# Routing on raw rows with a mean correction, and normalised rows written by ScalarE

### What is the reference?

```python
def _layernorm(x, axis=-1, eps=1e-05):
    m = jnp.mean(x, axis=axis, keepdims=True)
    v = jnp.var(x, axis=axis, keepdims=True)
    return (x - m) / jnp.sqrt(v + eps)
...
    def _L0_ffn_ref(x, Wr, Wg, Wu, Wd):
        ...
        logits = jnp.einsum('bsh,he->bse', x, Wr)
        probs = jax.nn.softmax(logits, axis=-1)
        topk_w, topk_idx = jax.lax.top_k(probs, TOP_K)
        topk_w = topk_w / jnp.sum(topk_w, axis=-1, keepdims=True)
        ...
        gate = jax.nn.silu(jnp.einsum('th,ehi->tei', xf, Wg))
        hidden = gate * jnp.einsum('th,ehi->tei', xf, Wu)
        out = jnp.einsum('tei,eih,te->th', hidden, Wd, cw)
...
    x = x + 0.5 * _L0_ffn_ref(_layernorm(x, axis=-1), L0_ffn_Wr, L0_ffn_Wg, L0_ffn_Wu, L0_ffn_Wd)
    x = x + _L0_attn_ref(_layernorm(x, axis=-1), ...)
    x = x + 0.5 * _L0_ffn_ref(_layernorm(x, axis=-1), L0_ffn_Wr, L0_ffn_Wg, L0_ffn_Wu, L0_ffn_Wd)
```

### What was edited?

In both expert layers TensorE transposes the raw rows X instead of XN and multiplies them by Wr; VectorE subtracts the row's mean times the column sums of Wr (one product of ones with Wr) and chooses the experts on that, without dividing by the deviation. The reciprocal deviation is worked out after the choice, and scales the difference of the two top logits before the exponential. ScalarE writes 13 of the 16 tiles of XN as x times rstd plus a shift; GpSimd keeps the other three. XN goes to DRAM in two halves. ScalarE also makes the cast copies of the constants, which VectorE made before, and starts the loads of the constants and of Wr. GpSimd fills kslot and qslot ahead of its normalised tiles, not behind them. The warming products ahead of the logits go from 10 to 8 in the first layer, without the wait for the rows, and from 28 to none in the second. The layer normalisation ahead of the attention is left as it was. Hunks that only declare tiles and semaphores, or rename the semaphore of the rotary tables, are left out.

```diff
...
@@ -426,6 +427,74 @@
                     nc.vector.tensor_scalar(XN[:, i, :], X[:, i, :], mv[:, i, 0:1], rstd[:, i:i + 1],
                                             ALU.subtract, ALU.mult).then_inc(s.xn, 1)
 
+        RAW_BANK, SUM_BANK, XT_BANK = 6, 0, (4, 5)
+
+        def ffn_norm_vector(dve, s, x_ready, order=range(NT)):
+            for n, i in enumerate(order):
+                x_ready(n)
+                last = nc.vector.bn_stats(stats[:, i, :], X[:, i, :])
+            chain(dve, last)
+            for i in range(NT):
+                last = nc.vector.bn_aggr(mv[:, i, :], stats[:, i, :])
+            last.then_inc(s.ln.var, 1)
+            dve.wait_ge(s.ln.var, 1)
+            dve.wait_ge(s.logits, 1)
+            wsum = PS[:, SUM_BANK, 0:E]
+            chain(dve, nc.vector.tensor_tensor(tmpE[:, 0], bc(wsum.unsqueeze(1), [P, NT, E]), bc(mv[:, :, 0:1], [P, NT, E]), ALU.mult))
+            dve.wait_ge(s.logits, 2)
+            raw = PS[:, RAW_BANK, 0:NT * E].rearrange("p (i e) -> p i e", e=E)
+            chain(dve, nc.vector.tensor_tensor(L[:, :, :], raw, tmpE[:, 0], ALU.subtract))
+
+        def ffn_deviation_vector(dve, s):
+            nc.vector.tensor_scalar(var[:, :], mv[:, :, 1], LN_EPS, None, ALU.add)
+            dve.wait_ge(s.ln.sd, 1)
+            chain(dve, nc.vector.reciprocal(rstd[:, :], newt[:, :]))
+            chain(dve, nc.vector.tensor_tensor(newt[:, :], rstd[:, :], rstd[:, :], ALU.mult))
+            chain(dve, nc.vector.tensor_tensor(newt[:, :], newt[:, :], var[:, :], ALU.mult))
+            chain(dve, nc.vector.tensor_scalar(newt[:, :], newt[:, :], -0.5, 1.5, ALU.mult, ALU.add))
+            chain(dve, nc.vector.tensor_tensor(rstd[:, :], rstd[:, :], newt[:, :], ALU.mult))
+            nc.vector.scalar_tensor_tensor(shift[:, :], mv[:, :, 0], -1.0, rstd[:, :], ALU.mult, ALU.mult).then_inc(s.ln.rstd, 1)
+            nc.vector.tensor_tensor(wts[:, 1, :], wts[:, 1, :], rstd[:, :], ALU.mult).then_inc(s.top2, 1)
+
+        def ffn_norm_scalar(act, s, between=None):
+            for g in range(4):
+                act.wait_ge(s.ln.T, g + 1)
+                nc.scalar.copy(XNT[:, g * CH:(g + 1) * CH], PS[:, XT_BANK[g % 2], :]).then_inc(s.ln.xnT, 1)
+            act.wait_ge(s.ln.var, 1)
+            nc.scalar.activation(newt[:, :], mv[:, :, 1], ACT.Sqrt, bias=eps[:, :]).then_inc(s.ln.sd, 1)
+            if between:
+                between()
+            act.wait_ge(s.ln.rstd, 1)
+            for i in range(NT):
+                if i not in POOL_TILES:
+                    nc.scalar.activation(XN[:, i, :], X[:, i, :], ACT.Identity, bias=shift[:, i:i + 1], scale=rstd[:, i:i + 1]
+                                         ).then_inc(s.ln.xn, 1)
+
+        def ffn_logits_tensor(pe, s, wait_x, tiles):
+
+            def logits(g):
+                pe.wait_ge(s.ln.xnT, g + 1)
+                for k, i in enumerate(tiles(g)):
+                    last = nc.tensor.matmul(PS[:, RAW_BANK, i * E:(i + 1) * E], XNT[:, (4 * g + k) * P:(4 * g + k + 1) * P], Wr[:, :],
+                                            start=True, stop=True)
+                if g == 3:
+                    last.then_inc(s.logits, 1)
+
+            nc.tensor.matmul(PS[:, SUM_BANK, 0:E], c("ones"), Wr[:, :], start=True, stop=True).then_inc(s.logits, 1)
+            for g in range(4):
+                wait_x(g)
+                if g >= 2:
+                    pe.wait_ge(s.ln.xnT, g - 1)
+                for k, i in enumerate(tiles(g)):
+                    last = nc.tensor.transpose(PS[:, XT_BANK[g % 2], k * P:(k + 1) * P], X[:, i, :], ident)
+                last.then_inc(s.ln.T, 1)
+                if g >= 1:
+                    logits(g - 1)
+            logits(3)
+
         def layernorm_gpsimd(pool, s):
 
             pool.wait_ge(s.rstd, 1)
@@ -439,6 +508,15 @@
             for g in range(4):
                 act.wait_ge(s.T, g + 1)
                 nc.scalar.copy(XNT[:, g * CH:(g + 1) * CH], PS[:, g % 2, :]).then_inc(s.xnT, 1)
+
+        def cast_constants(act):
+            act.wait_ge(const_in, 16)
+            nc.scalar.copy(lower_b[:, :], c("lower"))
+            nc.scalar.copy(ones_b[:, :], c("ones")).then_inc(casts, 1)
+            nc.scalar.copy(hsum_b[:, :], c("hsum"))
+            nc.scalar.copy(token_h[:, :], c("token1"))
+            nc.scalar.copy(tile_h[:, :, :], bc(c("jstart").unsqueeze(2), [P, SLOT_TILES, K2 * NT]))
+            nc.scalar.copy(slot_h[:, :, :], bc(c("iota").unsqueeze(2), [P, P, K2 * NT])).then_inc(casts, 1)
 
         def keep_warm(count, bank=7):
 
@@ -468,10 +546,8 @@
 
         def route_vector(dve, s):
 
-            dve.wait_ge(s.logits, 1)
-            logits = PS[:, 2, 0:NT * E].rearrange("p (i e) -> p i e", e=E)
+            src = L[:, :, :]
             for k in range(K2):
-                src = (logits, L[:, :, :])[k]
                 chain(dve, nc.vector.tensor_reduce(top[:, k, :], src, AX.X, ALU.max))
                 chain(dve, nc.vector.tensor_tensor(tmpE[:, k], src, bc(top[:, k, :].unsqueeze(2), [P, NT, E]), ALU.is_equal))
 
@@ -480,9 +556,10 @@
                 chain(dve, nc.vector.tensor_tensor(pick[:, k], bc(c("emark").unsqueeze(1), [P, NT, E]),
                                                    bc(first[:, k, :].unsqueeze(2), [P, NT, E]), ALU.is_equal))
                 if k == 0:
-                    chain(dve, nc.vector.scalar_tensor_tensor(L[:, :, :], pick[:, 0], -3.0e38, logits, ALU.mult, ALU.add))
+                    chain(dve, nc.vector.scalar_tensor_tensor(L[:, :, :], pick[:, 0], -3.0e38, L[:, :, :], ALU.mult, ALU.add))
             nc.vector.tensor_tensor(both[:, :, :], pick[:, 0], pick[:, 1], ALU.add).then_inc(s.both, 1)
-            nc.vector.tensor_tensor(wts[:, 1, :], top[:, 1, :], top[:, 0, :], ALU.subtract).then_inc(s.top2, 1)
+            chain(dve, nc.vector.tensor_tensor(wts[:, 1, :], top[:, 1, :], top[:, 0, :], ALU.subtract))
+            ffn_deviation_vector(dve, s)
             dve.wait_ge(s.ranks, 1)
             chain(dve, nc.vector.tensor_reduce(tot[:, :], PS[:, 4, 0:NT * E].rearrange("p (i e) -> p e i", e=E), AX.X, ALU.add))
 
@@ -503,6 +580,7 @@
             chain(dve, nc.vector.tensor_scalar(place_h[:, 0, :], first_slot[:, :], -ROUND, None, ALU.add))
             nc.vector.tensor_tensor(place_h[:, 1, :], pos[:, :], place_h[:, 0, :], ALU.subtract)
             n = K2 * NT
+            dve.wait_ge(casts, 2)
             chain(dve, nc.vector.tensor_tensor(OA[:, :, :], tile_h[:, :, :], bc(place_h[:, 0:1, :], [P, SLOT_TILES, n]), ALU.is_equal))
             nc.vector.tensor_tensor(OA[:, :, :], OA[:, :, :], bc(token_h[:, :].unsqueeze(1), [P, SLOT_TILES, n]), ALU.mult)
             for g in range(K2):
@@ -539,17 +617,10 @@
             act.wait_ge(pads, 1)
             nc.scalar.activation(warm[:, :], warm[:, :], ACT.Silu)
 
-        def route_logits(pe, s, g):
-
-            pe.wait_ge(s.ln.xnT, g + 1)
-            for i in range(4 * g, 4 * g + 4):
-                last = nc.tensor.matmul(PS[:, 2, i * E:(i + 1) * E], XNT[:, i * P:(i + 1) * P], Wr[:, :], start=True, stop=True)
-            if g == 3:
-                last.then_inc(s.logits, 1)
-
         def route_tensor(pe, s):
 
             pe.wait_ge(s.both, 1)
+            pe.wait_ge(casts, 1)
             m = both[:, :, :].rearrange("p i e -> p (i e)")
             nc.tensor.matmul(PS[:, 4, 0:NT * E], ones_b[:, :], m, start=True, stop=True)
             nc.tensor.matmul(PS[:, 3, 0:NT * E], lower_b[:, :], m, start=True, stop=False)
@@ -719,7 +790,7 @@
                                              bounds_check=NO_ROW - 1, oob_is_err=False).then_inc(s.y_out[j % RING], 16)
 
             pool.wait_ge(s.idx, 1)
-            pool.wait_ge(s.xn_out, 16)
+            pool.wait_ge(s.xn_out, 32)
             for j in range(RING):
                 gather(j)
             pool.wait_ge(s.idx, 2)
@@ -741,9 +812,12 @@
             nc.gpsimd.memset(marker[:, :], 0.0).then_inc(s.y_done, 1)
 
         def ffn_sync(sp, s, f):
-            sp.wait_ge(s.ln.xn, NT - len(POOL_TILES))
-            sp.wait_ge(s.ln.xn4, len(POOL_TILES))
-            sp.dma_start(xn_dram[f].rearrange("(p i) d -> p i d", i=NT), XN[:, :, :]).then_inc(s.xn_out, 16)
+            rows = xn_dram[f].rearrange("(p i) d -> p i d", i=NT)
+            for half in (slice(0, NT // 2), slice(NT // 2, NT)):
+                by_pool = len([i for i in POOL_TILES if i < half.stop])
+                sp.wait_ge(s.ln.xn, half.stop - by_pool)
+                sp.wait_ge(s.ln.xn4, by_pool)
+                sp.dma_start(rows[:, half, :], XN[:, half, :]).then_inc(s.xn_out, 16)
             sp.wait_ge(s.y_done, 1)
 
             yv = y_dram[f].rearrange("(k p i) d -> p k i d", k=K2, i=NT)
...
@@ -1353,8 +1427,6 @@
         def _(sp):
             for q in range(4):
                 sp.dma_start(X[:, 4 * q:4 * q + 4, :], x_rows[:, 4 * q:4 * q + 4, :]).then_inc(x_in[q], 16)
-            sp.dma_start(cst[:, :], const).then_inc(const_in, 16)
```

(43 more changed lines are left out.)

### What did one profiled run look like?

One profiled execution on the slowest core, in us unless ns is written; L12 is line 12 of the kernel. 1 busy time (PEld: TensorE's weight loads), 2 busy tenths in 40 slices (PEclk: granted clock), 3 DMA queues, 4 the chain that ended last, 5 costly groups with the idle time before them and its releaser, 6 DMA issues.

```text
span 813.3 us, 14693 instructions
## 1 busy us (share of the span) xinstructions
PE 710.2 (87%) x4890; PEld 340.6 (42%) x4891; DVE 516.5 (64%) x720; ACT 559.2 (69%) x777; POOL 199.7 (25%) x198
## 2 busy tenths in 40 slices
PE   3499999497899999999999999999999994999980
PEld 1378888143222222222222222222222244788870
DVE  7754444678558766966696678668766956544433
ACT  1223333332799999999999999999999942333332
POOL 5057776356000000000000000000000000677772
PEclk9589999598799999999999999999999996999995
DMA  9511111315210110011001001100100001111114
GB/s 290 202 42 48 46 46 47 123 52 180 69 49 16 41 39 20 24 40 33 10 37 39 27 12 39 39 21 19 39 0 0 1 1 53 38 47 43 49 45 158
DMA packets 23444, 43.23 MB, mean 53 GB/s; under 512 B 4226, under 2 KB 15590, under 8 KB 21936
## 3 DMA queue, kind: packets, MB, share of 16 engines
q1 hardware_dynamic: 17872, 30.90, 11.5%
q0 software_dynamic: 4672, 9.06, 3.9%
q10 hardware_dynamic: 864, 2.82, 0.9%
HBM read 30.89 MB, written 12.32 MB: 53 GB/s over the span
## 4 chain that ended last, share of the span: by engine, by line
PE 56%; issue 13%; DVE 8%; ACT 8%; POOL 7%; DMA 6%; SPq 0%; ACTq 0%; DVEq 0%; POOLq 0%
PE PS L1179 25%; PE PS L1152 18%; ACT shared L1220 7%; POOL xg L713 5%; PE PS L596 3%; DMA xg<-xn_dram,idx 3%; POOL y_dram L718 3%; PE PS L840 3%; PE PS L605 2%; DVE XN L426 1%; DMA shared<-y_dram 1%; DVE X L771 1%; PE PS L546 1%; PE PS L459 1%; PE PS L447 1%
## 5 line engine op out<-in xcount | busy, mean ns | idle before, releaser
L1220 ACT ACTIVATE shared<-PS 128x1024 f32<-128x1024 f32 x480 | 443.5, 1110 | 4.7 <-PE PS L1152 3.4
L1179 PE MATMUL PS<-shared,vslot 128*32 128x512 f32 x1920 | 256.9, 608 | 0.1
L1152 PE MATMUL PS<-qslot,kslot 64*128 64x512 f32 x1024 | 204.8, 464 | 8.3 <-ACT shared L1220 7.6
L1152 PEld LDWEIGHTS PS<-qslot,kslot 64*128 64x128 f32 x1024 | 86.6, 185 | 250.7 <-ACT shared L1220 244.3
L433 POOL TENSOR_SCALAR XN<-X,mv,rstd 128x128 f32<-128x128 f32 x9 | 7.5, 842 | 484.5 <-DVE rstd L422 484.5
L596 PE MATMUL PS<-xgT,wcur 128*128 128x128 f32 x864 | 112.8, 280 | 5.7 <-DVE wcur L691 3.3
L1266 DVE SCALAR_TENSOR_TENSOR XNT<-XNT,cosT 128x2048 f32<-128x2048 f32 x48 | 110.0, 2292 | 1.6
L596 PEld LDWEIGHTS PS<-xgT,wcur 128*128 128x128 f32 x864 | 101.8, 191 | 14.4 <-issue 8.5
L684 DVE TENSOR_TENSOR hidT<-PS,sg 128x384 f32<-128x384 f32 x72 | 40.2, 558 | 101.4 <-PE PS L596 101.4
L713 POOL DMA_INDIRECT xg<-xn_dram,idx x74 | 73.6, 995 | 62.6 <-DVE idx L516 40.6
L1275 DVE STREAM_TRANSPOSE sg<-PS 128x512 f32<-128x512 f32 x16 | 11.5, 717 | 118.7 <-PE PS L1179 118.7
(11 more groups left out here) (157 smaller groups left out, 507.5 us busy)
## 6 DMA issues: line engine op xcount, KB each, us to landing
kslot<-k_dram SPq DMA_DIRECT2D x30, 256.0 KB
shared<-y_dram SPq DMA_DIRECT2D x16, 256.0 KB, 5.7
qslot<-q_dram SPq DMA_DIRECT2D x31, 128.0 KB
xn_dram<-XN SPq DMA_DIRECT2D x2, 1024.0 KB, 3.9
k_dram<-shared SPq DMA_DIRECT2D x4, 512.0 KB, 3.1
q_dram<-shared SPq DMA_DIRECT2D x8, 256.0 KB, 2.8
Wgu<-in_L_ffn_Wg SPq DMA_DIRECT2D x1, 1584.0 KB, 9.4
Wgu<-in_L_ffn_Wu SPq DMA_DIRECT2D x1, 1584.0 KB, 13.7
```

The costliest lines, as they stand in the source:

```text
L1152: last = nc.tensor.matmul(PS[:, TAKE * (t % BUFS) + j, :], kslot[rows, r, kt * P:(kt + 1) * P].bitcast(F32R), qslot[rows, r, c_ // RG * CH ...
L1179: last = nc.tensor.matmul(PS[32 * c_:32 * c_ + 32, V_BANK[r], :], weights, powers, start=(at == 0), stop=(at == NT - 1))
L1220: nc.scalar.activation(EXP[:, u:u + TAKE, :], PS[:, b:b + TAKE, :], ACT.Exp, scale=LN2).then_inc(exped, 1)
```

### What were the times without the change?

| | us |
|---|---|
| time, median of 3 runs | 815.71 (813.68 to 815.88) |
| the profiled execution's own time | 815.14 |
| span of the profiled execution | 813.3 |
| TensorE matmul busy in the span | 710.2 |
| ScalarE busy | 559.2 |
| VectorE busy | 516.5 |
| GpSimd busy | 199.7 |
| mean granted TensorE clock | 0.941 of full speed |

### What did the forecast say?

One chain from statistics to gather was taken to set the time ahead of each expert layer. Minus 24.0 us, plus 1.0 for the deviation, plus 1.5 for the loads gave minus 21.5: 794.2 us, between 790 and 799.5.

### What happened to the run time?

Faster: a run takes 0.83% less time than it did.

| | before | after |
|---|---|---|
| time, us (median of 6 runs each) | 815.74 (813.68 to 818.75) | 809.14 (807.26 to 810.96) |
| ratio after to before, 95% interval | | 0.9917 (0.9896 to 0.9938) |
| span of the profiled execution, us | 813.3 | 807.3 |
| TensorE / VectorE / ScalarE / GpSimd busy, us | 710.2 / 516.5 / 559.2 / 199.7 | 709.7 / 498.7 / 576.0 / 198.9 |

A forecast was written before the change was run, and what follows sets the result against it.

The forecast's parts named there:

- what leaves the chain ahead of an expert layer leaves the total: Ahead of each expert layer: no other engine has work to fill the chain, so time taken off it shortens the kernel.
- The choice was put at 11.8 us: First layer: raw logits run beside the statistics, two operations of about 0.35 us remain, so the choice starts 16.5 us earlier.
- The XN store was said to land before the indices: Expert layers: ScalarE's casts, its XN tiles and the store end before the indices, about 14.5 us behind the choice.
- the attention's loads to cost the first gathers 1 to 2 us: First layer: the rotary and attention loads now run into the first gathers, adding 1 to 2 us.
- minus 7.5 us was forecast at the choice: Second layer: with 0.7 us for the correction, the choice starts at 669.4 us and not 676.90.
- The deviation behind the choice: Both layers: eight operations of about 0.2 us, mostly inside VectorE's wait for TensorE's ranks, add 0.5 us per layer.
- ScalarE's casts: ScalarE: some 5,800 columns at 0.58 us for 512, about 7 us.
- its 13 XN tiles: ScalarE: its 13 tiles of XN take about 4 us.
- GpSimd's fills: First layer, likelier smaller gain: fills beside the statistics hold VectorE up, gaining 11 to 12 us; time 799 us.
- The way to slower that was named: Attention: less warming drops its granted clock from 0.97 to 0.93, costing about 23 us, ending at 817; no cause seen.

### Why was the prediction wrong?

The prediction gave 794.2 us, a gain of 21.5; the kernel took 809.14, a gain of 6.6. Its direction was right. It held that what leaves the chain ahead of an expert layer leaves the total; in the first layer 9.9 us left the chain at the choice, and 1.0 us was left of it behind the attention.

The main cause is that the store of XN, on which the first gather waits, shared the DMA engines with the attention's loads. With these loads spread over the expert tiles, and nothing else changed, the kernel took 802.62 us, 0.91% of the time of before less than as it was made. Next to it stands the lower TensorE clock under the first layer's logits: with 14 warming products for 8, and nothing else changed, it took 803.53 us, 0.60% less. These shares are uncertain by about 0.4 and 0.3 points, so that the first is the larger is not clear of the noise. With both edits the kernel took 797.75 us, 1.56% less, about 12.7 us of the 14.9 that were missing.

- **The choice was put at 11.8 us, right behind the statistics; it began at 18.44.** The step that failed took the end of the statistics for what the choice waits for, and priced the raw logits at nothing because they run beside. (Its own terms, 9.90 us and two operations of 0.35, make 10.6; no row is given for the other 1.2 us.) The statistics did end at 10.68 us, and the logits do run beside them, but TensorE's chain of transposes and products ran from 7.3 to 18.0 us at the lower of the clock's two levels (1.2 and 2.4 GHz): 3.42 us for the last 16 products, where the same 16 took 1.90 us at the higher one. TensorE had done its 8 warming products by 4.7 us and then idled until Wr landed at 7.3. With 14 in place of 8 the choice began at 13.48 us. Over all profiled executions of the changed kernel and its variants, the choice began at 17.32 to 18.44 us in the three with 8 warming products, and at 13.48 to 14.31 in the three with 14.
- **The XN store was said to land before the indices, and the attention's loads to cost the first gathers 1 to 2 us.** This step failed by what the loads would meet. They stand behind ScalarE's part of the routing in the program. The change put the XN tiles there too, but its queue issued the loads from 26.08 us on, before those tiles were all written; so 2.8 MB of loads ran beside the store of 1 MB. The store's second half landed 9.6 us after its issue, and the first gather stood 6.3 us (33.34 to 39.60) behind finished indices. With the loads moved behind expert tiles the halves landed in 2.6 us and the gather followed the indices at once. The Trainium skill's page "DMA: Bandwidth & Descriptors" states, in "Issuing engines are not separate DMA queues", that transfers issued by different engines share the same 16 DMA engines and interleave; this trace agrees, since a store issued by SyncE took 9.6 us beside ScalarE's loads and 2.6 us without them.
- **The late gather cost more than its wait.** The granted clock fell to 0.50 while TensorE waited, the first tile's 12 products took 2.90 us against 1.58, and the lead over the kernel before fell from 3.7 us at the gather to 2.2 at the first scatter. The prediction had no term for this.
- **Second layer: minus 7.5 us was forecast at the choice, 5.2 came.** The same step failed: the correction was ready at 667.99 us, and the choice waited 2.42 us for TensorE's logits. Most of that is the chain of transposes, copies and products that the prediction left out: where the last 16 products ran wholly at the higher clock and took 1.90 us, as in both runs that only moved or spread the loads, the wait was still 1.67 us. In the changed kernel they took 2.64 us, as the granted clock fell below 1.00 among them. Whether the 28 warming products that the change took out ahead of this chain would have held the clock was not tried.
- **What held.** The deviation behind the choice cost 0.2 us and 0.1 us (0.5 each forecast): from the choice to the indices it was 14.51 us before and 14.72 after in the first layer. ScalarE's casts took 5.4 us and its 13 XN tiles 5.1, where 7 and 4 were forecast. ScalarE's XN tiles cost nothing where the store was undisturbed, as in the second layer, where the gather stood 0.46 us behind the start of the index operation before and after alike. GpSimd's fills, now beside the statistics, did not hold VectorE up: four row statistics took 0.87 us beside the fill, as without it. The Trainium skill's page "SBUF — State Buffer" describes the port pair that VectorE and GpSimd share (section "SBUF: two separate sides") as an exclusive lock for VectorE operations in a two-port mode, held by whichever operation started first while the other waits. The traces agree with the wait, though no run here shows the lock or the mode itself: the 13 XN operations took 11.24 us across GpSimd's fills in the first layer of the kernel before and 3.58 us in its second layer, without fills.
- **The way to slower that was named did not come.** The attention's granted clock over its 550 us was 0.97 before and 0.96 after.

With spread loads and 14 warming products the kernel's ratio to before was 0.9761, a gain of 19.5 us by the time of before; 2 of the forecast's 21.5 are still missing. In its profiled execution, whose span is 17.7 us shorter than before and so 3.8 us short of the forecast, the first layer's choice began at 14.31 us, 2.5 later than the 11.8 forecast, and the second layer's choice was again 2.5 us short, at 2.63 us of waiting for TensorE. The two make 5.0 us, more than is missing; the smaller terms gave back the rest, and which of them did is not worked out.

### What carries over to other kernels?

When a stage is taken off a chain, work out the whole of the branch that becomes the last one, at the clock its engine will really have, before the end of the other branch is taken as the new start. And look for every transfer whose issue hangs on the engine that was sped up or rearranged: a load that was harmless where the chain had no DMA in it can land on a store that the chain waits for. Moving it into another busy stretch in one burst moved much of the price there (about 6 us in the expert tiles), while spreading it left about 1 us.

### What did the runs show of the hardware?

- In the first 18 us of the changed kernel the granted clock is listed as 1.00, but TensorE's products took the times of the lower level: 3.42 us for the 16 last logit products, as in the kernel before from 24 to 28 us, where 0.50 is listed. In this trace the durations are to be trusted for the start of the run, not the column.
- The first layer's stream of transposes and small products stayed at the lower level's times for over 10 us (7.3 to 18.0) behind 8 warming products and 2.6 us of idling, and ran at the higher level's for 6 us (7.15 to 13.0) behind 14 without that gap. In the slow case TensorE is listed as busy nearly without a break from 8 to 18 us. More warming did not always hold the clock: with spread loads and 14 warming products the stream fell to the lower level within its last 16 products (3.02 us). In the second layer a like stream began at the higher level and fell within its last 16 products in four of six executions (2.39 to 2.96 us), and not in the other two (1.90).
- ScalarE's queue issued the first load at 26.08 us while the activations that stand ahead of it in the program ran on, the XN tiles until 29.13 and two more until 32.17: here the issue of a transfer ran ahead of the engine's arithmetic in front of it.
